# Output tiles requested at slot 4 of a turn, summed from slot 2, stored in the turn behind

### What does this kernel compute?

```python
h = _layernorm(x, axis=-1) * (1 + ca) + sa
x = x + ga * _L0_attn_ref(h, L0_attn_W)
h = _layernorm(x, axis=-1) * (1 + cb) + sb
x = x + gb * _L0_ffn_ref(h, ...)   # routed (6 of 32 experts) + shared
```

### What does the change do?

The request for two tiles moves from slot 1 of SyncE's turn to slot 4 (`XG // 2`). The six steps of the sums move from slots 0 to 5 of VectorE's turn to slots 2 to 7. ScalarE stores the two finished tiles in slots 1 and 2 of the turn behind, where it did so in slots 6 and 7 of the same turn. As `ago` has to name the turn before, the first and the last of the twelve turns stand outside the loop, which now has five rounds of two turns; the last two stores of the twelve turns come after all of them.

```diff
--- before.py
+++ after.py
@@ -55,6 +55,7 @@
     FIRST_SUM = 16
     HALF_TURNS = NT // TILES
     SUMMED = (BLOCKS // XG - FIRST_SUM) // HALF_TURNS
+    assert HALF_TURNS == 2
     assert NH == 2 and E == PADS * (FULL // XG - PAD_TURN) and E == 1 << 5 and P == 1 << 7
     assert all(done_by(b) <= XG * (FIRST_SUM + HALF_TURNS * b - 2) for b in range(SUMMED))
     assert FIRST_SUM + HALF_TURNS * SUMMED == BLOCKS // XG and FULL < XG * FIRST_SUM
@@ -366,13 +367,20 @@
                 begin_turn(q)
                 for k in range(XG):
                     one(XG * q + k, q, k)
-            with eng.Fori(0, SUMMED) as b:
-                for half in range(HALF_TURNS):
-                    q = HALF_TURNS * b + (FIRST_SUM + half)
-                    begin_turn(q)
-                    for k in range(XG):
-                        one(XG * q + k, q, k)
-                        in_turn(b, half, k)
+
+            def summing_turn(b, half, ago):
+                q = HALF_TURNS * b + (FIRST_SUM + half)
+                begin_turn(q)
+                for k in range(XG):
+                    one(XG * q + k, q, k)
+                    in_turn(b, half, k, ago)
+
+
+            summing_turn(0, 0, None)
+            with eng.Fori(0, SUMMED - 1) as b:
+                summing_turn(b, 1, (b, 0))
+                summing_turn(b + 1, 0, (b, 1))
+            summing_turn(SUMMED - 1, 1, (SUMMED - 1, 0))
             if deep:
                 begin_turn(BLOCKS // XG)
             for r in range(BLOCKS, BLOCKS + deep):
@@ -495,8 +503,8 @@
                     sp.wait_ge(scattered[p], 16 * NT * TOP_K * (B // 2))
                 sp.wait_ge(table_loaded, 2)
 
-            def load_tile(b, half, k):
-                if k != 1:
+            def load_tile(b, half, k, ago):
+                if k != XG // 2:
                     return
 
                 for n in range(XG):
@@ -1063,17 +1071,18 @@
                 apart(act)
                 copy(yb[n], bank[6 + n % 2][:, 0:D]).then_inc(y_ready, 1)
 
-            def store_sums(b, half, k):
-                if k >= XG - TILES:
-                    j = k - (XG - TILES)
-                    act.wait_ge(out_ready, NT * b + (TILES * half + j + 1))
+            def store_sums(b, half, k, ago):
+                if ago and k in range(1, 1 + TILES):
+                    of, half_of = ago
+                    j = TILES * half_of + k - 1
+                    act.wait_ge(out_ready, NT * of + (j + 1))
                     apart(act)
-                    store_tile(act, NT * b + (TILES * half + j))
+                    store_tile(act, NT * of + j)
 
             run_blocks(act, [copy_out, copy_rows, copy_hidden, silu], [5, 0, 3, 1], 1, in_turn=store_sums)
-            for j in range(NT):
-                act.wait_ge(out_ready, NT * SUMMED + j + 1)
-                store_tile(act, NT * SUMMED + j)
+            for n in range(NT * SUMMED - TILES, NT * SUMMED + NT):
+                act.wait_ge(out_ready, n + 1)
+                store_tile(act, n)
 
 
             def store(n, k):
@@ -1559,23 +1568,23 @@
                 tile = tile_of(xs, 0, NT * b + j)
                 v.tensor_tensor(tile, tile, total[j], ALU.add).then_inc(out_ready, 1)
 
-            def sum_tiles(b, half, k):
+            def sum_tiles(b, half, k, ago):
 
                 one, two = TILES * half, TILES * half + 1
-                if k == 0:
+                if k == 2:
                     halve(b, one)
-                elif k == 1:
+                elif k == 3:
                     halve(b, two)
-                elif k == 2:
+                elif k == 4:
                     pair_up(b, one)
                     pair_up(b, two)
-                elif k == 3:
+                elif k == 5:
                     finish(b, one)
                     finish(b, two)
-                elif k == 4:
+                elif k == 6:
                     gate_tile(b, one)
                     add_tile(b, one)
-                elif k == 5:
+                elif k == 7:
                     gate_tile(b, two)
                     add_tile(b, two)
 
```

### What did one profiled run look like?

One profiled execution on the slowest core, in us unless ns is written; L12 is line 12 of the kernel. 1 busy time (PEld: TensorE's weight loads), 2 busy tenths in 40 slices (PEclk: granted clock), 3 DMA queues, 4 the chain that ended last, 5 costly groups with the idle time before them and its releaser, 6 DMA issues.

```text
span 735.9 us, 18618 instructions
## 1 busy us (share of the span) xinstructions
PE 674.3 (92%) x3390; PEld 525.8 (71%) x3391; DVE 415.8 (56%) x1489; ACT 377.2 (51%) x1179; POOL 422.0 (57%) x437
## 2 busy tenths in 40 slices
PE   5999999999999998699999999999998999989964
PEld 3665766566656665478778888888887877878844
DVE  5358686868686888655622222333345655646573
ACT  2454444444434342255566666666665656646630
POOL 1000757575757575766767777656656656646660
PEclk9999999999999999699999999999999999999987
DMA  5896223232323232956677777565588798777846
GB/s 175 282 352 218 111 94 119 86 120 85 118 85 120 92 121 93 344 167 200 208 237 253 233 240 224 165 188 176 172 301 299 261 311 287 272 233 254 280 177 229
DMA packets 85199, 146.82 MB, mean 200 GB/s; under 512 B 13827, under 2 KB 67485, under 8 KB 84896
## 3 DMA queue, kind: packets, MB, share of 16 engines
q1 hardware_dynamic: 60576, 87.02, 37.3%
q0 software_dynamic: 19968, 55.09, 20.2%
q10 hardware_dynamic: 4608, 4.20, 1.7%
HBM read 81.85 MB, written 68.59 MB: 204 GB/s over the span
## 4 chain that ended last, share of the span: by engine, by line
PE 44%; DVE 21%; DMA 11%; issue 9%; ACT 3%; SPq 2%; DVEq 1%; POOL 1%; POOLq 1%; ACTq 0%
PE bank L860 16%; PE bank L893 7%; DMA hT<-sorted_dram 6%; PE bank L849 4%; PE bank L688 4%; DMA y_dram<-h,place 4%; PE bank L652 3%; PE bank L872 2%; PE bank L812 2%; DVE dn_s L1374 2%; ACT dn_s L919 2%; DVE dn_s L1377 1%; DVE th L1248 1%; PE bank L904 1%; DVE st L1101 1%
## 5 line engine op out<-in xcount | busy, mean ns | idle before, releaser
L591 POOL DMA_INDIRECT y_dram<-h,place x224 | 229.2, 1023 | 133.1 <-issue 69.0
L562 POOL DMA_INDIRECT sorted_dram<-late,pos x192 | 189.5, 987 | 160.5 <-issue 124.5
L860 PE MATMUL bank<-gu_s,V 128*128 x896 | 234.4, 384 | 0.7 <-ACT V L1044 0.7
L860 PEld LDWEIGHTS bank<-gu_s,V 128*128 128x128 f32 x896 | 153.3, 191 | 14.9 <-issue 1.5
L893 PE MATMUL bank<-dn_s,h2T 128*128 x448 | 133.9, 381 | 0.2 <-ACT h2T L1056 0.2
L1064 ACT COPY h<-bank 128x256 f32<-128x256 f32 x224 | 83.6, 373 | 76.1 <-PE bank L893 58.4
L1050 ACT ACTIVATE h2T<-bank 128x128 f32<-128x128 f32 x224 | 62.9, 281 | 61.9 <-PE bank L860 61.3
L893 PEld LDWEIGHTS bank<-dn_s,h2T 128*128 128x128 f32 x448 | 85.2, 191 | 12.3 <-issue 0.8
L1044 ACT COPY V<-bank 128x256 f32<-128x256 f32 x224 | 84.7, 379 | 10.9 <-PE bank L849 10.9
L1056 ACT COPY h2T<-bank 128x128 f32<-128x128 f32 x224 | 63.8, 285 | 1.0 <-PE bank L872 0.5
L872 PE MATMUL bank<-ident,h2T 128*128 128x128 f32 x224 | 62.1, 277 | 2.3 <-DVE h2T L1474 2.3
(11 more groups left out here) (187 smaller groups left out, 958.6 us busy)
## 6 DMA issues: line engine op xcount, KB each, us to landing
hT<-sorted_dram SPq DMA_DIRECT2D x84, 152.0 KB
KT<-sorted_dram SPq DMA_DIRECT2D x84, 152.0 KB
late<-y_dram SPq DMA_DIRECT2D x14, 768.0 KB
gu_s<-guT SPq DMA_DIRECT2D x2, 4096.0 KB, 28.1
shared<-y_dram SPq DMA_DIRECT2D x7, 768.0 KB
ga_all<-y_dram SPq DMA_DIRECT2D x7, 768.0 KB
sorted_dram<-pad SPq DMA_DIRECT2D x33, 152.0 KB
V<-sorted_dram SPq DMA_DIRECT2D x28, 152.0 KB
```

Source lines behind the costliest of these rows:

```text
L562: g.indirect_dma_start(out=sorted_dram[:, :], out_offset=bass.IndirectOffsetOnAxis(ap=pos[p][:, t, j:j + 1].bitcast(U32), axis=0), in_=row ...
L591: g.indirect_dma_start(out=y_dram[:, :], out_offset=bass.IndirectOffsetOnAxis(ap=dest[n][:, 0:1].bitcast(U32), axis=0), in_=yb[n], in_offs ...
L860: last = mm(bank[2 + n % 2][:, 0:2 * I], xgT[n % 2][:, P * k:P * (k + 1)], gu_s[:, k, bass.ds(e, 1), :].rearrange("p a n -> p (a n)"), sta ...
```

### How fast was the old version?

| what | value |
|---|---|
| time, median of 3 | 740.56 us (739.69 to 742.54) |
| profiled execution: its own time, its span | 737.66 us, 735.9 us |
| mean granted TensorE clock | 0.979 |
| PE busy (share of the span) | 674.3 us (92%) |
| PEld, DVE, ACT, POOL busy | 525.8, 415.8, 377.2, 422.0 us |
| DMA moved | 146.82 MB, mean 200 GB/s |

### Faster or slower?

The kernel now needs 1.0% less time.

The changed kernel takes 731.75 us (median of 4 runs, 729.0 to 732.13) against 740.88 us before (median of 4 runs in all, 739.69 to 742.54): a ratio of 0.9896, with a 95% interval of 0.9857 to 0.9936. By the ratio that is 7.7 us less, by the two medians 9.1 us.

What follows compares the result with a forecast made beforehand. TensorE was taken to set the pace in the last twelve turns, about 13 us each; of 9.5 us of waits and about 2 us of lost clock some 7 us return, the rest going to DMA: 733.5 us, range 729 to 740.

Steps and rivals of the forecast that it cites:

- Rows of a block stand behind the tiles in SyncE's queue: Last twelve turns: slot-2 rows go out behind two tile requests, so TensorE waits 9.5 us, seven times, for rows.
- The stores leave ScalarE's path: ScalarE in the summing turns: its stores move behind the sums, removing only a short wait off the critical path.
- The sum: Twelve summing turns: of 9.5 us of waits and about 2 us of lost clock, some 7 us come back.
- The rest goes to the DMA: Loss not regained goes to transfers: DMA share already 0.90 over 592 to 606 us, VectorE waits 18.8 us for scatters.
- The strongest way to the other side: Transfers saturate at 13 us turns, scatters delay VectorE, two outside turns cost start-up: 744 us; slower by over 0.5%: 0.08.
- The leads: Request to use of rows: about 5.5 us before, some 8 us for slot 5 after, so a 7.4 us landing fits.

### Why was the prediction right, and where it was not?

The prediction was 733.5 us (729 to 740), faster; 731.75 us was measured. The mechanism it named is there and is enough for the gain; what it left out is a second one in the same change that is enough too.

**Rows of a block stand behind the tiles in SyncE's queue, and TensorE waits for them: right, and shown.** Before, TensorE waited 9.5 us in the twelve turns that sum output tiles, each time for the rows of the slot behind the tile request. Those rows landed 6.0 to 8.7 us after their own request, the rows of the two slots ahead of the tiles after 2.1 to 3.1 us. After, that wait is gone. With nothing changed but the request (slot 4 instead of slot 1) the kernel took 731.5 us, 0.9901 of before (0.9866 to 0.9936), and the wait fell to 1.0 us. That it is the queue and not the bytes alone was tried by sending the tiles from ScalarE's queue at about the old moment: 727.68 us, and no wait for rows but in the one turn whose tiles were left in SyncE's queue; the same kernel with all tiles in SyncE's queue at slot 1 had 3.0 us of such waits and took 730.64 us. The rows of slot 2 landed after 4.1 to 5.8 us with the tiles in the other queue and after 6.0 to 8.1 us with them in the same one. The Trainium skill says in "DMA: Bandwidth & Descriptors", section "Queues, rings and completion order", that a transfer engine takes the descriptors of one ring in order and takes turns between the rows of queues. The traces agree: a block's 152 KB, requested behind 1.5 MB of tiles in the same queue, landed 7.43 us later; with the tiles in the other queue TensorE did not wait for it.

**The stores leave ScalarE's path, "a short wait off the critical path": wrong.** This is the step that failed: it put the move of the stores at nothing. Moving the stores alone, with the request left at slot 1, took 731.11 us, 0.9904 of before (0.9866 to 0.9943): the same gain again. The rest of that move, the two turns written outside the loop, had no effect by itself (0.999, 0.9962 to 1.0017), and the two slots by which the sums come later were not needed: with the request alone moved and the sums early, VectorE waited 12.1 us for tiles and TensorE lost only 2.7 us by it. What the prediction looked at was ScalarE's wait, and with the stores moved that wait is harmless: kept in its place, it left the kernel at 731.87 us. What costs is where the two 128 KB stores of a turn leave, at its end, while the next two tiles are on their way: with the stores of the turn behind issued there, where ScalarE finds the sums long done, the kernel took 734.67 us, about half way back. Whether the issue on ScalarE or the transfers cost it, and by which path they reach TensorE, is open: with the stores alone moved TensorE's waits for rows were still 8.9 us in the one trace, of an execution 2.8 us above the median.

**The main cause of the gain** has two parts, either of which is enough by itself: the rows of a block no longer stand right behind the tiles (731.5 us with the request alone moved), and the stores no longer leave beside the next tiles (731.11 us with the stores alone moved). For the first the traces show the path, for the second only the times speak. As the change was made they don't add up: both together took 731.75 us. The forecast owes something to luck here, as two gains that add up would have brought some 7 us more. Nor do they always fail to add: the whole change with the request at slot 2 took 727.29 us, and with it at slot 1 730.64 us. One thing that stands against slot 4 is in the traces: with the request at slot 4, with and without the rest of the change, TensorE once waits 2.0 us behind VectorE, at 639 us, some 8 us after a pause of GpSimd, and in the other eight traces no wait behind VectorE is longer than 1.2 us.

**The sum: some 7 us back of 9.5 us of waits and 2 us of lost clock: right in size.** From the first to the last of the twelve turns the kernel took 157.7 us before and 151.1 us after, 6.6 us less. The measured ratio, 0.9896, is 7.7 us; the medians of the few runs differ by 9.1 us, and the profiled execution of before was 3.2 us quicker than its median. So the forecast's 7 us fit. The stores, which the sum left out, did not spoil it, since they added nothing once the request had moved.

**The rest goes to the DMA: shown for about half of it.** 8.1 us of loss remain in the twelve turns, and TensorE's waits there are 3.2 us, all behind VectorE. In one turn, 3.9 us too long, a pause of GpSimd met the tile request: VectorE waited 3.10 us for a scatter, TensorE 2.00 us for VectorE, the clock fell to its lower level, and 59 matmul records were left in a stretch of 14 us that holds 77 elsewhere. The other 4 us or so are spread thinly and not traced to a transfer. The strongest way to the other side, transfers that saturate and two turns outside the loop that cost, did not come: in two stretches of 14 us the DMA share was 0.92 and 0.83 with TensorE busy all the time, and with the two turns written outside the loop and nothing else changed the kernel took what it took before (0.999).

**The leads, the time from the request of a block's rows to their use: right at both places named, too short between them.** The prediction reckoned with 5.5 us between the request of the slot-2 rows and their use; its own two times, 589.91 and 595.7 us, give 5.8 us, and over the twelve turns before it was 5.8 to 8.3 us, the short ones in turns where TensorE then waited. For the rows of slot 5 it reckoned with 8 us; after, it was 7.9 us or more in every turn, and they landed after 5.6 to 7.4 us, as forecast. By the same count a request at slot 2 should have brought back half of the waits. It took 727.29 us, with 1.6 us of waits for rows and leads of 7.1 to 8.3 us where 6.2 us were expected: the best place tried for a request in SyncE's queue.

### What carries over to other kernels?

Two tiles of 768 KB ahead of it in its queue made a block's rows land 6.0 to 8.7 us after their request, where the rows ahead of the tiles took 2.1 to 3.1 us. So put a long transfer where the next short one has enough time left, or in another queue. Before a gain is put down to one line of a change, take each line alone: here two moves each gave all of it, and undoing the predicted one changed nothing that could be measured. A store that nobody waits for can still have a cost by its place in the turn: here 2.8 us of 731.87 us.

### What did the runs show of the hardware that was not expected?

- The kernel before spreads by more than the kernel with its stores moved: 733.22 to 746.95 us in the last 23 runs, and the longest have the lower mean granted clock (746.95 us at 0.970, 745.5 us at 0.971; 733.22 and 733.72 us at 0.980). With the stores alone moved, six runs lay within 729.66 to 733.9 us, at 0.977 to 0.981. In the traces the drops inside the twelve turns follow long waits of TensorE: 2.83 us before, 2.00 us after. But such a wait does not always bring a drop: with the request alone moved TensorE waited 2.03 us at the same place, and the four matmuls behind it took 1.13 us at a granted clock of 1.00, where after 2.00 us they took 2.00 us. With the stores at their old slots of the turn behind, a wait of 2.85 us brought none either.

```profile
638.81 0.33 PE L872 MATMUL bank<-ident,h2T 128*128 128x128 f32 x1 [2.03 <-DVE h2T L1474]
639.00 1.13 PE L860 MATMUL bank<-gu_s,V 128*128 x4
```

- GpSimd pauses at the same output scatters in all ten traces. Inside the twelve turns it is ahead of the 177th of the 224: 4.0 to 4.3 us from one scatter's start to the next, at 630 to 641 us, where the usual distance is 1.3 to 1.6 us. Ahead of the 90th, long before, it is 3.7 us. What the pause costs differs: TensorE then waits 2.0 us behind VectorE in the two traces with the tiles requested at slot 4, and not in the others. Its cause was not looked for.
